# Next tile's rows transposed behind the scores into a second buffer, and the first query bank freed alone

### What does this kernel compute?

```python
h = rmsnorm(x, ln1_w)                       # rows of 256
q = rmsnorm(h @ wq, qnorm_w)                # 16 heads of 128, mean over all 2048
k = rmsnorm(h @ wk, knorm_w)                # 4 heads of 128
v = h @ wv
q, k = rope(q), rope(k)                     # first 64 numbers of a head
scores = einsum('bhqd,bhkd->bhqk', q, k) / sqrt(128), causal
attn = softmax(scores)
x1 = x + einsum('bhqk,bhkd->bhqd', attn, v) @ wo
```

### What does the change do?

Three things in the looped steps. The next tile's rows are transposed right behind the scores instead of behind the fourth query bank, and their high and low parts go to one of two buffers by the parity of the step (ScalarE's part behind the second query bank's square, with the third bank's square now ahead of the exponential; VectorE's part ahead of the exponential's sum). VectorE takes the query mean ahead of the turn back. The first half of the queries is scaled as two banks, and the values wait for the first bank alone; this split is done in steps 0 and 1 too.

```diff
-        hT_h = sb("hT_h", [P, KD, P], F32R, ph1)
-        hT_l = sb("hT_l", [P, KD, P], F32R, ph1)
+        hT_h = [sb(f"hT_h{i}", [P, KD, P], F32R, ph1) for i in range(2)]
+        hT_l = [sb(f"hT_l{i}", [P, KD, P], F32R, ph1) for i in range(2)]
...
+        s_q0 = sem("first_q_bank_scaled")
...
@@ TensorE, step
-                if q:
-                    q_columns(0 if mid and not wo else 2, 4)
+                def next_rows_T():
                     pe.wait_ge(s_kpost, t + 1)
                     rows_T(t + 1)
+
+                if q:
+                    if wo:
+                        next_rows_T()
+                    q_columns(0 if mid and not wo else 2, 4)
+                    if not wo:
+                        next_rows_T()
...
                         if wo:
-                            pe.wait_ge(s_qpost, 2 * t + 1)
+                            pe.wait_ge(s_q0, t + 1)
...
@@ ScalarE, step
                 if q and (wo or not mid):
                     for n in range(2):
                         q_squares(t, n, mid)
+                if q and wo:
+                    rows_high(t + 1, 1 - par)
+                    q_squares(t, 2, mid)
                 if mid:
                     act_e.wait_ge(s_sub, t)
                     nc.scalar.activation(prob[:, :, :], sm[:, :, :], ACT.Exp, scale=SCALE).then_inc(s_exp, 1)
...
-                elif q:
+                elif q and not wo:
                     q_squares(t, 2, mid)
                 if q:
                     q_squares(t, 3, mid)
-                    rows_high(t + 1)
+                    if not wo:
+                        rows_high(t + 1, 1 - par)
...
@@ VectorE, step
+                def q_mean():
+                    dve.wait_ge(s_qss, 4 * t + 4)
+                    V.tensor_reduce(qkr[:, 2:3], qkss[:, 0:4], AX.X, ALU.add).then_inc(s_qsum, 1)
+                    dve.wait_ge(s_qsum, t + 1)
+                    V.tensor_scalar(qkr[:, 0:1], qkr[:, 2:3], 1.0 / (H * DH), EPS, ALU.mult, ALU.add).then_inc(s_qms, 1)
...
+                    if q and wo:
+                        rows_low(t + 1, 1 - par)
                     dve.wait_ge(s_exp, t)
                     V.tensor_reduce(psm[:], prob[:], AX.X, ALU.add).then_inc(s_sum2, 1)
...
                                     ALU.mult).then_inc(s_p, 1)
+                    if q and wo:
+                        q_mean()
                     dve.wait_ge(s_p, t)
                     V.transpose(pT[:].rearrange("p g n -> p (g n)"), prob[:].rearrange("p u c -> p (u c)")).then_inc(s_pT, 1)
...
-                if q:
...
-                    rows_low(t + 1)
+                if q and not wo:
+                    q_mean()
+                    rows_low(t + 1, 1 - par)
                 if q:
                     dve.wait_ge(s_qr, t + 1)
-                    straight(qkr[:, 0:1], qv[:, 0:2 * BANK], 0, H // 2)
-                    swapped(qkr[:, 0:1], qv[:, 0:2 * BANK], 0, H // 2).then_inc(s_qpost, 1)
+                    r = qkr[:, 0:1]
+                    straight(r, qv[:, 0:BANK], 0, REP)
+                    swapped(r, qv[:, 0:BANK], 0, REP).then_inc(s_q0, 1)
+                    straight(r, qv[:, BANK:2 * BANK], REP, H // 2)
+                    swapped(r, qv[:, BANK:2 * BANK], REP, H // 2).then_inc(s_qpost, 1)
```

More of the change, by code:

```diff
@@ L512, in cond0, with columns @@
                               start=True, stop=True).then_inc(s_c0, 1)
-            def columns(dst, n):
+            def columns(dst, n, par):
                 for k in range(KD):
-                    last = passes(dst, hT_h[:, k, :], hT_l[:, k, :], wqkv_h[:, n, k, :], wqkv_l[:, n, k, :],
+                    last = passes(dst, hT_h[par][:, k, :], hT_l[par][:, k, :], wqkv_h[:, n, k, :], wqkv_l[:, n, k, :],
                                   k == 0, k == KD - 1)
@@ L582, in step @@
                     pe.wait_ge(s_hTl, t + 1)
-                    columns(X2[:], 0).then_inc(s_k, 1)
+                    columns(X2[:], 0, par).then_inc(s_k, 1)
                     pe.wait_ge(s_vc, t)
-                    columns(X3[:], 1).then_inc(s_v, 1)
+                    columns(X3[:], 1, par).then_inc(s_v, 1)
                 if mid:
@@ L618, in q_columns @@
                             pe.wait_ge(s_wl, n + 3)
-                        columns(qbanks[:, n, :], n + 2).then_inc(s_q, 1)
+                        columns(qbanks[:, n, :], n + 2, par).then_inc(s_q, 1)
                 if t0:
@@ L986, in heads_copy, with rows_high @@
                                          ACT.Copy).then_inc(s_trA, 1)
-            def rows_high(t):
+            def rows_high(t, par):
                 act_e.wait_ge(s_hT, t + 1)
                 for k in range(KD):
-                    last = nc.scalar.activation(hT_h[:, k, :], X2[:, k * P:(k + 1) * P], ACT.Copy,
+                    last = nc.scalar.activation(hT_h[par][:, k, :], X2[:, k * P:(k + 1) * P], ACT.Copy,
                                                 scale=lnw[:, 0, k:k + 1])
@@ L1077, in _ @@
             act_e.wait_ge(s_cst, 16 * 2)
-            rows_high(0)
+            rows_high(0, 0)
             piece_high(2)
@@ L1458, in heads_copy, with rows_low @@
                               tr_bank[n][:, :].rearrange("p (r a c) -> p r a c", r=REP, a=BT)).then_inc(s_trD, 1)
-            def rows_low(t):
+            def rows_low(t, par):
                 dve.wait_ge(s_hTh, t + 1)
                 for k in range(KD):
-                    last = V.scalar_tensor_tensor(hT_l[:, k, :], X2[:, k * P:(k + 1) * P], lnw[:, 0, k:k + 1],
-                                                  hT_h[:, k, :].bitcast(F32), ALU.mult, ALU.subtract)
+                    last = V.scalar_tensor_tensor(hT_l[par][:, k, :], X2[:, k * P:(k + 1) * P], lnw[:, 0, k:k + 1],
+                                                  hT_h[par][:, k, :].bitcast(F32), ALU.mult, ALU.subtract)
                 last.then_inc(s_hTl, 1)
@@ L1585, in step @@
                     swapped(qkr[:, 0:1], qv[:, 2 * BANK:], H // 2, H).then_inc(s_qpost, 1)
-            rows_low(0)
+            rows_low(0, 0)
             dve.wait_ge(s_crow[1], 16 * 3)
```

### What did one profiled run look like?

How to read it: one execution, slowest core, us unless ns; L and a number is a source line. 1 busy time by engine, 2 the same in 40 slices (tenths; PEclk the granted TensorE clock), 3 DMA queues, 4 the chain that set the end, 5 groups by cost and what they waited for, 6 DMA issues and landing times.

```text
span 453.8 us, 7653 instructions
## 1 busy us (share of the span) xinstructions
PE 393.7 (87%) x2579; PEld 318.4 (70%) x2587; DVE 279.9 (62%) x660; ACT 195.2 (43%) x499; POOL 201.8 (44%) x221
## 2 busy tenths in 40 slices
PE   1675888989898898879899999998999999999835
PEld 0454668787787787766788888675777777777623
DVE  2687777776867766874656556597444454444416
ACT  3375353444444353374443334654444443444510
POOL 5685031212122131226446543136777777777510
PEclk9998899999999999999999999999999999999969
DMA  6881000000000005404998000112333333333269
GB/s 188 291 240 18 2 1 1 0 1 0 0 0 0 0 0 153 127 0 124 252 260 171 8 1 0 58 36 71 102 97 104 105 103 108 96 103 105 81 192 293
DMA packets 36714, 39.65 MB, mean 87 GB/s; under 512 B 5345, under 2 KB 31889, under 8 KB 36561
## 3 DMA queue, kind: packets, MB, share of 16 engines
q1 hardware_dynamic: 31521, 26.72, 20.8%
q0 software_dynamic: 5024, 12.59, 8.8%
q10 hardware_dynamic: 144, 0.00, 0.0%
HBM read 31.05 MB, written 8.26 MB: 87 GB/s over the span
## 4 chain that ended last, share of the span: by engine, by line
PE 47%; issue 23%; DVE 10%; POOL 9%; DMA 5%; ACT 3%; SPq 1%; POOLq 0%; DVEq 0%; ACTq 0%
PE qbanks L813 12%; PE bank L832 9%; PE bank L502 3%; PE bank L504 3%; PE bank L503 3%; POOL qk L1306 3%; PE qbanks L502 2%; PE qbanks L803 2%; PE qbanks L504 2%; PE bank L822 2%; PE qbanks L503 2%; DVE qk L1443 2%; POOL crows L1245 2%; DMA back<-expert_rows 2%; DMA wqkv<-in_L_ffn_wq 2%
## 5 line engine op out<-in xcount | busy, mean ns | idle before, releaser
L813 PE MATMUL qbanks<-w,xT 128*128 x188 | 63.6, 461 | 0.9 <-ACT xT L1157 0.9
L1361 POOL DMA_INDIRECT expert_rows<-yb,sidx x47 | 46.4, 986 | 19.2 <-issue 10.7
L1353 POOL DMA_INDIRECT xg<-feature_rows,gidx x47 | 45.9, 976 | 14.2 <-issue 13.0
L832 PE MATMUL bank<-w_s,aT 88*128 x188 | 48.6, 380 | 1.4 <-DVE aT L1736 1.4
L1742 DVE TENSOR_TENSOR prod<-h,qbanks 128x176 f32<-128x176 f32 x47 | 15.9, 338 | 52.1 <-ACT h L1165 52.1
L832 PEld LDWEIGHTS bank<-w_s,aT 88*128 88x128 f32 x188 | 35.5, 190 | 14.0 <-issue 1.9
L1306 POOL TENSOR_TENSOR qk<-qk,rot 128x512 f32<-128x512 f32 x16 | 20.5, 1279 | 53.7 <-DVE rot L1450 53.7
L813 PEld LDWEIGHTS qbanks<-w,xT 128*128 128x128 f32 x188 | 32.0, 190 | 11.3 <-issue 1.4
L502 PE MATMUL bank<-wo_h,oT_h 128*128 128x256 f32 x128 | 37.3, 292 | 0.7 <-DVE oT_l L1581 0.7
L503 PE MATMUL bank<-wo_l,oT_h 128*128 128x256 f32 x128 | 35.8, 279 | 0.0
L504 PE MATMUL bank<-wo_h,oT_l 128*128 128x256 f32 x128 | 35.8, 279 | 0.0
(11 more groups left out here) (240 smaller groups left out, 1069.1 us busy)
## 6 DMA issues: line engine op xcount, KB each, us to landing
w<-in_L_ffn_w_routed SPq DMA_DIRECT2D x4, 1408.0 KB
back<-expert_rows SPq DMA_DIRECT2D x7, 512.0 KB, 6.8
w_s<-in_L_ffn_w_routed SPq DMA_DIRECT2D x2, 1408.0 KB
wqkv<-in_L_ffn_wq SPq DMA_DIRECT2D x4, 512.0 KB, 6.7
wo_raw<-in_L_ffn_wo SPq DMA_DIRECT2D x4, 512.0 KB, 4.4
wa<-in_L_ffn_qnorm_w SPq DMA_DIRECT2D x1, 1024.0 KB, 9.8
wg_s<-in_L_ffn_wg SPq DMA_DIRECT2D x2, 512.0 KB, 5.6
wu_s<-in_L_ffn_wu SPq DMA_DIRECT2D x2, 512.0 KB, 6.7
```

The source lines that it names most:

```text
L813: last = pe.matmul(qbanks[:, 2 + i % 2, 0:2 * HID], xT[i % 2][:, k, :], w13[:, k, bass.ds(e, 1), :].rearrange("p a n -> p (a n)"), start=k ...
L832: last = pe.matmul(down_bank[i % 2][:, 0:D], aT[i % 2][0:HC, k, :], w2_s[0:HC, k, bass.ds(e, 1), :].rearrange("p a n -> p (a n)"), start=k ...
L1353: nc.gpsimd.indirect_dma_start(xg[i % RING][:], None, feat[:, :], bass.IndirectOffsetOnAxis(ap=gidx[:, i:i + 1].bitcast(U32), axis=0),).th ...
L1361: nc.gpsimd.indirect_dma_start(yrows[:, :], bass.IndirectOffsetOnAxis(ap=sidx[:, i:i + 1].bitcast(U32), axis=0), yb[i % RING][:], None,).t ...
```

### What were the times without the change?

| what | value |
| --- | --- |
| median of 3 runs | 455.17 us (454.86 to 457.09) |
| profiled execution | 455.74 us |
| its span | 453.8 us |
| mean granted TensorE clock | 0.984 of full speed |
| TensorE (PE) busy | 393.7 us, 87% |
| VectorE (DVE) busy | 279.9 us, 62% |
| GpSimd (POOL) busy | 201.8 us, 44% |
| ScalarE (ACT) busy | 195.2 us, 43% |
| GpSimd's root of the query mean (line 1301), mean of 8 | 554 ns |
| VectorE's turn back of the probabilities (line 1548), one of step 5 | 0.71 us |
| TensorE's last output product ahead of the values, in that step | 136.85 us, for 0.28 us |
| chain that ended last: GpSimd's root (line 1301) stands in it at | 115.14, 135.75, 156.36, 176.98 us |

### Did it help?

The kernel now needs 1.1% less time.

The changed kernel took 451.89 us (median of 4 runs, 450.10 to 453.38) where the kernel before took 456.13 (4 runs): a ratio of 0.9889, 95% interval 0.9845 to 0.9933. So the change makes the kernel faster by 1.1 to 1.3%, some 5 to 6 us by these ratios; the medians alone differ by 4.2 us in the first measurement and by 6.4 in the second.

A forecast was written before the change was run, and what follows sets the result against it. TensorE, nearly gapless in the loop, was held by value products waiting for VectorE's chain. Six steps' 7.2 us gain, less 0.5 us allowed for steps 0 and 1, gave 448.5 us, range 446.9 to 452.0.

The forecast's parts named there:

- Taking the next rows' low part out of VectorE's tail, together with a mean ahead of the turn back, brings the scaling forward: VectorE, looped steps: the low part fits the 0.70 us exponential wait; GpSimd's 0.55 us root runs under the 0.71 us turn.
- Freeing the first bank alone saves most of the second bank's scaling: VectorE's query scaling before the value products: 512 columns with swaps take about 1.2 us where 1024 took 2.07.
- The third bank's square delays the exponential by 0.2 us: ScalarE, looped steps: the 0.57 us square now stands ahead of the exponential, which was estimated to start 0.2 us later.
- the case that was set against the forecast: Looped steps: the square delays mean and first scaling, the hole stays, 0.5 us longer scaling pushes the scores; 458 us.
- Six steps give 7.2 us: TensorE before the value products: first bank free near 137.2 instead of 138.40, closing some 1.2 of each 1.32 us hole.
- Two scalings in place of one cost 0.5 us, and 0.5 us are allowed for steps 0 and 1: VectorE: splitting costs roughly 0.5 us more in every step, mostly outside the path; 0.5 us allowed for steps 0 and 1.
- Later stages only shift: Stages after the looped steps: they should only shift.

### Why was the prediction right, and where its size was off?

The forecast was 448.5 us, in a range of 446.9 to 452.0; 451.89 was measured. The main cause of the measured gain is the one forecast: the value products no longer wait for VectorE. In the trace of before TensorE waited 7.9 us in the six looped steps for the scaling of the first two query banks; in the trace after not at all, and a looped step went from 20.62 to 19.27 us.

That the median fell inside the range is partly luck: it lies 0.11 us below the upper end, and its four runs go from 450.10 to 453.38. The forecast also started from 455.17 us for the kernel before, which later measured 456.13 to 457.81. As a difference, 6.7 us were forecast; the medians give 4.2 in the first measurement and 6.4 in the second.

- *Taking the next rows' low part out of VectorE's tail, together with a mean ahead of the turn back, brings the scaling forward: right, but only together.* With the rows moved alone the kernel took 457.25 us against 457.81, no difference, and a step was 0.11 us longer: VectorE then waited 0.66 us for GpSimd's root, which the low part had covered. With the mean moved as well it took 454.88, and a step 0.61 us less.
- *Freeing the first bank alone saves most of the second bank's scaling: right.* With that part alone the kernel took 453.77 us, and a step 0.74 us less. The two parts add up: 0.61 and 0.74 make 1.35, as the whole change has.
- *The third bank's square delays the exponential by 0.2 us: right in kind, 0.12 measured.* It is smaller than what the rest takes out, so the case that was set against the forecast (the hole stays, the longer scaling pushes the scores, 458 us) did not come.
- *Six steps give 7.2 us: a little short.* The forecast had the first bank free at 137.2 us, 0.1 behind the end of the output products ahead of the values, and so 1.2 of each 1.32 us hole closed. Its own terms (0.7 us less by the low part, 0.2 more by the exponential, 1.2 for the first bank, from 136.33) add up to 137.0, and so it came: in the trace after those products end at 136.50 and the bank is done at 136.40, so the whole hole closes. The stretch from step 2's scores to step 8's values gained 8.10 us, and 8.11 in a second execution.
- *Two scalings in place of one cost 0.5 us, and 0.5 us are allowed for steps 0 and 1: the cost was 0.37, and what is shown in step 1 is 0.36.* That is how much TensorE's wait ahead of step 2's first transposes grew (1.37 to 1.73 us). The profiled execution of the changed kernel was later than that, 3.47 us at step 2's scores, and a second one 0.89 us. Part of it lies between step 1's values and step 2's scores: the stretch took 11.04 us before, 12.97 and 12.78 in the two executions of the changed kernel, with a clock of 0.86 instead of 1.00 between 56 and 68 us, and 11.41 with the first bank freed alone, which has the same split and full clock. The other 1.54 us of the profiled execution came before step 1's values, where the second execution was 0.85 us early, so they are not shown to be the change's. Both had half clock between 20 and 30 us; between 40 and 55 us the clock was 0.89 in the first, 1.00 in the second and 0.77 before. The forecast gave no term to a clock that moves.
- *Later stages only shift: not quite.* Between step 8's values and the transposes of the sigmoids the changed kernel lost 0.55 and 0.53 us in its two traces, with a clock of 0.83 instead of 1.00 between 190 and 200 us. This term had been put at nothing.

What of the lateness ahead of the loop belongs to the change is only partly settled. Kernels that leave the first two steps as they were start step 2's scores at 66.14 to 69.27 us (67.11 in the trace of before), so that point moves by 3 us without the change. With the split confined to the loop the kernel took 449.08 us where the whole change took 450.25 on the same chip; that leaves room for 0.36 us alone and for more.

### What carries over to other kernels?

When an engine waits for a chain, look at what each member of the chain covers: an instruction taken out of it gains nothing where it had been hiding another engine's latency, until that latency is moved under something else too. Hand a bank over as soon as the one consumer's part is done, not with its neighbours; here a wait on half of the work was worth more (0.74 us a step) than moving a whole stage (0.61). And where a change closes holes of TensorE, compare several executions' granted clocks before a gain that went missing is put down to the change.

### What did the runs show of the hardware that was not expected?

The granted clock differs from execution to execution of one kernel: 0.963 to 0.985 (mean 0.976) in 28 executions of the kernel before, 0.961 to 0.973 (mean 0.970) in ten of the changed one, 0.969 to 0.980 (mean 0.974) in ten with the split confined to the loop. The Trainium skill (TensorE: Matmul & The Clock Gate, Part 1 on the clock gate) says that how many matmuls run at the low clock varies between runs of one kernel; the mean clocks of these executions agree with that.

Half clock also came up behind step 8's values in all five traces in which the query mean had been moved (0.69 to 0.83 between 190 and 200 us), and in none of the three in which it had not (1.00). TensorE's 3.0 us wait ahead of these values is the same in all eight. From these values to the transposes of the sigmoids the three took 17.88 to 17.89 us and the five 18.42 to 19.76; in the first trace of the changed kernel the clock was 0.59 from 194 to 198 us. What makes the difference was not tried; without it the change would gain another 0.5 us or more in these traces.
